# Embedding tower on one core: table rests through PSUM, block 0's ids by matmul, picks four tables ahead, last exchange in long rows

**Trace summary.** One profiled execution on the slowest core, in us unless ns is written; L12 is line 12 of the kernel. 1 busy time (PEld: TensorE's weight loads), 2 busy tenths in 40 slices (PEclk: granted clock), 3 DMA queues, 4 the chain that ended last, 5 costly groups with the idle time before them and its releaser, 6 DMA issues.

```text
span 369.3 us, 14367 instructions
## 1 busy us (share of the span) xinstructions
PE 329.5 (89%) x6258; PEld 311.0 (84%) x6258; DVE 235.5 (64%) x207; ACT 131.7 (36%) x286; POOL 251.9 (68%) x264
## 2 busy tenths in 40 slices
PE   0777476999999799999999999999999999998777
PEld 0666466998999698999989999999999999997766
DVE  4899546995469454796549763995479664960131
ACT  2365151342334223433334432343344333343212
POOL 6888777777777777777777777777777777770000
PEclk9999998999999899999999999999999999999989
DMA  6999723863446623565346733574457534611410
GB/s 177 268 272 258 170 84 101 174 151 82 104 100 162 114 69 89 140 135 111 84 109 163 124 78 85 142 147 101 92 127 143 108 87 104 167 55 27 66 41 0
DMA packets 53929, 44.42 MB, mean 120 GB/s; under 512 B 33235, under 2 KB 48080, under 8 KB 53906
## 3 DMA queue, kind: packets, MB, share of 16 engines
q1 hardware_dynamic: 44100, 26.98, 33.1%
q0 software_dynamic: 8192, 16.79, 18.2%
q10 hardware_dynamic: 1614, 0.31, 0.5%
HBM read 38.08 MB, written 5.98 MB: 119 GB/s over the span
## 4 chain that ended last, share of the span: by engine, by line
PE 72%; POOL 17%; issue 6%; DMA 4%; DVE 0%; ACT 0%; ACTq 0%; POOLq 0%
POOL rows L349 17%; PE ring_m L389 16%; PE ring_m L390 15%; PE gram L421 12%; PE ring_t L401 7%; PE ring_m L428 5%; PE ring_m L429 4%; PE ring_m L430 4%; DMA rows<-in_tbl,ids_all 3%; PE mlp L428 3%; PE mlp L429 2%; PE mlp L430 2%; DMA ids_all<-in_row_ids 0%; PE ring_t L428 0%; PE ring_t L429 0%
## 5 line engine op out<-in xcount | busy, mean ns | idle before, releaser
L349 POOL DMA_INDIRECT rows<-in_tbl,ids_all x256 | 251.0, 981 | 79.1 <-issue 74.4
L725 DVE TENSOR_TENSOR onehot<-idb,numbers 125x2048 fp32r<-125x2048 int32 (+1 forms) x88 | 184.7, 2134 | 33.0 <-PE ring_m L390 30.1
L389 PE MATMUL ring_m<-onehot,tab_hi 125*128 125x256 f32 x656 | 168.8, 295 | 15.3 <-DVE tab_lo L772 10.1
L390 PE MATMUL ring_m<-onehot,tab_lo 125*128 125x256 f32 x656 | 163.3, 287 | 0.0
L389 PEld LDWEIGHTS ring_m<-onehot,tab_hi 125*128 125x128 f32 x656 | 128.6, 196 | 16.7 <-issue 16.4
L390 PEld LDWEIGHTS ring_m<-onehot,tab_lo 125*128 125x128 f32 x656 | 128.7, 196 | 0.0
L555 ACT COPY et<-ring_t 128x512 f32<-128x512 f32 x64 | 42.2, 660 | 73.9 <-PE ring_t L401 73.7
L421 PE MATMUL gram<-et 128*27 128x27 f32 x4096 | 55.0, 195 | 7.9 <-issue 6.8
L421 PEld LDWEIGHTS gram<-et 128*27 128x27 f32 x4096 | 45.9, 107 | 18.7 <-issue 8.9
L401 PE MATMUL ring_t<-ident,rows 128*128 128x128 f32 x256 | 40.8, 282 | 10.8 <-DMA rows<-in_tbl,ids_all 10.0
L549 ACT COPY et<-ring_m 128x256 f32<-128x256 f32 x80 | 27.9, 410 | 51.7 <-PE ring_m L390 50.6
(11 more groups left out here) (70 smaller groups left out, 244.8 us busy)
## 6 DMA issues: line engine op xcount, KB each, us to landing
idb<-in_col_ids SPq DMA_DIRECT2D x80, 128.0 KB
scratch<-zc SPq DMA_DIRECT2D x28, 182.2 KB
stage<-in_tbl SPq DMA_DIRECT2D x10, 448.0 KB
rows<-in_tbl,ids_all POOLq DMA_INDIRECT x256
z<-scratch SPq DMA_DIRECT2D x16, 117.0 KB
dense_x<-in_r_dense_x SPq DMA_DIRECT2D x8, 128.0 KB
stage<-in_W_top SPq DMA_DIRECT2D x3, 256.0 KB
z<-scratch SPq DMA_DIRECT2D x7, 104.0 KB
```

Source lines behind the costliest of these rows:

```text
L349: pool.indirect_dma_start(out=rows[:, t, k, :], out_offset=None, in_=tables[f], in_offset=bass.IndirectOffsetOnAxis(ap=ids_all[:, b, t, k: ...
L389: nc.tensor.matmul(out, tab_hi[0:ROWS, FIRST[j] + k, :], chosen[:, k - c, :], start=(k == 0), stop=False)
L390: last = nc.tensor.matmul(out, tab_lo[0:ROWS, FIRST[j] + k, :], chosen[:, k - c, :], start=False, stop=(k == CHUNKS[j] - 1))
L725: nc.vector.tensor_tensor(unit_slots(i).rearrange("p n (s r) -> p n s r", r=WIDE), ids, row, ALU.is_equal).then_inc(onehot_ready, 1)
```

**Starting point.**

| what | value |
|---|---|
| median of 3 runs | 370.02 us (368.94 to 371.36) |
| the profiled execution | 371.08 us, its span 369.3 us |
| PE busy | 329.5 us (89%) |
| POOL busy | 251.9 us (68%) |
| DVE busy | 235.5 us (64%) |
| ACT busy | 131.7 us (36%) |

**Reference program.**

```python
e = jnp.stack([tbl_0[ids[:, 0]], ..., tbl_25[ids[:, 25]]], axis=1)     # (2048, 26, 128)
combined = jnp.concatenate([e, r_dense_x[:, None, :]], axis=1)         # (2048, 27, 128)
z = jnp.einsum('bfd,bgd->bfg', combined, combined)[:, TRIU_I, TRIU_J]  # (2048, 351)
h = jnp.concatenate([z, r_dense_x], axis=1)
h = jnp.maximum(h @ W_top1 + b_top1, 0.0)
h = jnp.maximum(h @ W_top2 + b_top2, 0.0)
y = h @ W_top3
```

**Change tried.**

- Block 0's ids come in one DMA over ten partitions, and a matmul with a broadcast column of the identity spreads a table's ids over the partitions of a PSUM bank; the other blocks load them broadcast as before.
- ScalarE makes a second rounded copy of each table unit in two PSUM banks, and VectorE takes the rest from that copy, in two halves, instead of from `tab_hi` in SBUF.
- TensorE picks the first four tables of a block in the block before: two among the products, chunk by chunk, two behind them. The transposes of the second half all move among the products, and all 24 MLP terms of the block before are dealt among them, three to a piece; in the last block 16 terms go ahead of the last four pieces. The weights are loaded and split later.
- The last block's products go to another scratch by half and quarter, in rows of 32 times 27 values, and come back in pieces of 32 values a row to `z_last`, which lies in the one-hots' memory. The second half is shared by the queues of SP and ACT. The last layer of block 6 goes behind the first layer of block 7.

```diff
+HALF_BANKS = [(i, h) for i, u in enumerate(TABLE_UNITS) for h in range((u[2] + 3) // 4)]
+LO_UPTO = [sum(1 for i, h in HALF_BANKS if i <= k) for k in range(NU)]
+NL = len(HALF_BANKS)
...
+    scratch_last = nc.dram_tensor("scratch_last", (TL, Q, F * F, G), fp32, kind="Internal").ap()
...
+        numbers_first = sb("numbers_first", [P, sum(sorted(set(CHUNKS))), WIDE])
...
+        z_last = nc.alloc_sbuf_tensor_at("z_last", [P, ZC, C], fp32, offset=onehot_place + 2 * 8 * C * 4)
...
+        spare = ps("spare", [P, 512])
+        numbers = spare[:, 0:sum(rowid) * WIDE].rearrange("p (n r) -> p n r", r=WIDE)
...
-        TURNS = {1: (0, 0), 3: (0, 1), 5: (0, 2), 7: (0, 3), 8: (1, 0), 9: (1, 1)}
+        AHEAD = 4
+        TURNS = {4: (0, 0), 5: (0, 1), 7: (0, 2), 9: (0, 3)}
+        TURNS_FIRST = {4: (0, 0), 5: (0, 1), 7: (0, 2), 8: (0, 3)}
+        NEXT_CHUNKS = [0, 2, 2, 2, 2, 2, 3, 3]
...
+        def ids_over_partitions(b, j):
+            if early(b, 1):
+                return spare[:, C:2 * C] if j % 2 else mlp[:, 0:C]
+            return idb[:, j % IDB, :]
+        def half_bank(i, h):
+            j, c, n = TABLE_UNITS[i]
+            first, m = FIRST[j] + c + 4 * h, min(4, n - 4 * h)
+            return slice(first, first + m), slice(4 * h * D, (4 * h + m) * D), gram[h][0:ROWS, 0:m * D]
...
+            if last_block(b):
+                return zc_last[:, t, :, GS * u:GS * (u + 1)]
...
+        def store_last(queue, t, q, written):
+            queue.dma_start(scratch_last[t, q].rearrange("(i j) s -> i (j s)", j=F),
+                            zc_last[32 * q:32 * q + F, t].rearrange("p j s -> p (j s)")).then_inc(written, 16)
+        def load_last(queue, t, q, k):
+            base = scratch_last[t, q].offset
+            n = min(ZI, F - 1 - ZI * k)
+            c = q * TL * G + t * G
+            src = bass.AP(scratch_last.tensor, base + (28 * ZI * k + 1) * G, [[28 * G, n], [G, ZD], [1, G]])
+            queue.dma_start(z_last[0:n * ZD, k, c:c + G], src).then_inc(last_loaded[k], 16)
+            if k == ZC - 1:
+                src = bass.AP(scratch_last.tensor, base + 14 * G, [[28 * G, ZD], [1, G]])
+                queue.dma_start(z_last[ZROWS - ZD:ZROWS, k, c:c + G], src).then_inc(last_loaded[k], 16)
...
+            sp.dma_start(ids_first[:, :], col_ids[:, 0:C]).then_inc(ids_first_loaded, 16)
...
+            def last_exchange():
+                sp.wait_ge(products_copied, g_use(NB - 1, 0, GU - 1) + 1)
+                for q in range(Q):
+                    store_last(sp, 0, q, last_written[0])
+                sp.wait_ge(onehot_used, (NB - 1) * NU + UNITS_UPTO[NT - 2])
+                sp.wait_ge(last_written[0], Q * 16)
+                for k in range(ZC):
+                    for q in range(Q):
+                        load_last(sp, 0, q, k)
+                sp.wait_ge(products_copied, NB * TL * GU)
+                for q in range(Q // 2):
+                    store_last(sp, 1, q, last_written[1])
+                sp.wait_ge(last_written[1], Q // 2 * 16)
+                for k in range(ZC):
+                    for q in range(Q // 2):
+                        load_last(sp, 1, q, k)
...
+            def spread_ids(j):
+                if j >= 2:
+                    pe.wait_ge(onehot_ready, UNITS_UPTO[j - 2])
+                nc.tensor.matmul(ids_over_partitions(0, j), ident[0:NT, j:j + 1].broadcast_to([NT, P]), ids_float[:, :],
+                                 start=True, stop=True).then_inc(ids_spread, 1)
...
             def one_block(b):
                 behind = not early(b, 1)
-                share = 1 if last_block(b) else (L1_TERMS + L2_TERMS) // (2 * TL * GU)
-                for j in range(1, STEPS):
-                    if j in TURNS:
-                        transpose_rows(b, *TURNS[j])
+                for j in range(AHEAD, STEPS):
+                    if turn(b, j):
+                        transpose_rows(b, *turn(b, j))
                     pick_rows(b, j)
                 if behind:
                     wait_for_layer1(b - 1)
+                dealt = 0
                 for n in range(2 * TL * GU):
-                    if n in (2, 3):
+                    if not last_block(b):
+                        for c in range(sum(NEXT_CHUNKS[:n]), sum(NEXT_CHUNKS[:n + 1])):
+                            pick_chunks(b + 1, c // 8, c % 8, 1)
+                        share = 3
+                    else:
+                        share = [3, 3, 3, 3, 4, 0, 0, 0][n]
+                    if behind:
+                        mlp_terms(b - 1, dealt, share)
+                        dealt += share
+                    products(b, n // (2 * GU), n // 2 % GU, n % 2)
+                    if n < TU:
                         transpose_rows(b, 1, n)
+                if last_block(b):
+                    mlp_terms(b - 1, dealt, L1_TERMS + L2_TERMS - dealt)
+                else:
+                    for j in range(2, AHEAD):
+                        pick_rows(b + 1, j)
                     if behind:
-                        mlp_terms(b - 1, share * n, share)
-                    products(b, n // (2 * GU), n // 2 % GU, n % 2)
-                if last_block(b):
-                    mlp_terms(b - 1, share * 2 * TL * GU, L1_TERMS + L2_TERMS - share * 2 * TL * GU)
-                else:
-                    pick_rows(b + 1, 0)
-                if behind:
-                    layer3(b - 1)
-            pick_rows(0, 0)
+                        layer3(b - 1)
+            pe.wait_ge(ids_float_ready, 1)
+            for j in range(2):
+                spread_ids(j)
+            for j in range(AHEAD):
+                pick_rows(0, j)
             one_block(0)
             pe.wait_ge(weights_loaded, 2 * 16)
             with pe.Fori(1, NB - 1) as b:
...
-            wait_for_layer1(NB - 1)
+            wait_for_dense(NB - 1)
             for i in range(ZC + 1):
                 for o in range(H1 // P):
                     layer1(NB - 1, o, i)
+            layer3(NB - 2)
...
+                for k, (unit, h) in enumerate(HALF_BANKS):
+                    if unit == i:
+                        chunks, cols, bank = half_bank(i, h)
+                        if i == 0:
+                            act.wait_ge(banks_cleared, len(gram))
+                        else:
+                            act.wait_ge(lo_ready, HALF_BANKS.index((i - 1, h)) + 1)
+                        nc.scalar.copy(bank.bitcast(f32r), stage[0:ROWS, i % STAGES, cols]).then_inc(hi_spread, 1)
...
             def finish(b):
                 behind = not early(b, 1)
+                copy_transposed(b, 1, 0)
                 if behind:
                     relu1(b - 1, 0)
+                copy_products(b, 0, 0)
+                copy_transposed(b, 1, 1)
+                if behind:
+                    relu1(b - 1, 1)
                 copy_transposed(b, 1, 2)
-                copy_products(b, 0, 0)
+                if behind:
+                    relu1(b - 1, 2)
+                copy_products(b, 0, 1)
                 copy_transposed(b, 1, 3)
                 if behind:
-                    relu1(b - 1, 1)
-                    relu1(b - 1, 2)
-                copy_products(b, 0, 1)
-                if behind:
                     relu1(b - 1, 3)
-                    round_dense(b)
+                else:
+                    weight_hi(0)
                 copy_products(b, 1, 0)
                 if behind:
+                    round_dense(b)
+                else:
+                    weight_hi(1)
+                if behind and not last_block(b):
                     relu2(b - 1)
                 copy_products(b, 1, 1)
-                if behind:
-                    copy_y(b - 1)
...
+            def last_exchange():
                 act.wait_ge(products_copied, NB * TL * GU)
-                for q in range(Q):
-                    if not on_sp(b, TL - 1, q):
-                        store_products(act, b, TL - 1, q)
-            def last_z(b):
-                act.wait_ge(l2_full, b * L2_UNITS)
-                act.wait_ge(scratch_written, (b + TL) * Q * 16)
-                load_z(act, ZC - 1)
-            def finish_last(b):
-                copy_transposed(b, 1, 2)
-                copy_products(b, 0, 0)
-                copy_transposed(b, 1, 3)
-                relu1(b - 1, 0)
-                copy_products(b, 0, 1)
-                copy_products(b, 1, 0)
-                relu1(b - 1, 1)
-                copy_products(b, 1, 1)
-                last_transfers(b)
-                relu1(b - 1, 2)
-                relu1(b - 1, 3)
-                round_dense(b)
-                relu2(b - 1)
-                last_z(b)
-                copy_y(b - 1)
+                for q in range(Q // 2, Q):
+                    store_last(act, 1, q, last_written[2])
+                act.wait_ge(onehot_used, NB * NU)
+                act.wait_ge(last_written[2], Q // 2 * 16)
+                for k in range(ZC):
+                    for q in range(Q // 2, Q):
```

(146 more changed lines are left out.)

98 lines of the change are left out of this document (52 added, 46 removed).

**After the run.** Change in run time: +2.4%.

The changed kernel takes 378.75 us (median of 4 runs, 376.94 to 380.74), the kernel before 369.62 us over the same session: ratio 1.0241, 95% interval 1.0168 to 1.0314. It is slower by 2.4%. The profiled execution took 376.94 us, the shortest of the four; its span is 375.1 us against 369.3 us.

The account below looks back on a forecast made before the run. TensorE was taken to bound the repeated blocks, with GpSimd's gathers just beside it. From 370 us, 6 (head), 3 (middle) and 4 (tail: 3 and 1) came off, giving 357 us; range 351 to 362.5 us.

Parts of the forecast that it names:

- low end of the forecast range: Whole kernel: 351 us, if all the idle time of the head is gained and the tail is shorter by 6 us.
- Tail: 3 us: After the last product copy: z loads start some 3 us sooner with their own place and long store rows; 3 us.
- held by layer 2: Tail: z loads start only at 352.45 us because layer 2 of the block before shares z's memory.
- The prediction's own way to a slower kernel: Eight z loads per queue take 6 us, tail grows 4 us, head gains nothing: 374 us; slower by over 1%: 0.03.
- Tail: 1 us from layer terms: End of the kernel: layer terms placed better among the last products save 1 us.
- Head: 6 us of 8.8 us of idle TensorE: Behind block 0's picks: four tables' picks of block 1 fill idle stretches of 4.7 and 4.1 us; 6 us counted.
- Repeated blocks: forecast unchanged: Repeated blocks: TensorE busy nearly all of 41 us, gathers taking 40 us beside it; no gain was counted for them generally.
- Gathers: Head: some seven gathers beside table subtractions fall from 1.77 to 0.95 us; about 6 us of the gather queue.
- middle: Block from 103 to 144 us: earlier gathers stay ahead of a TensorE 6 us earlier, removing idle time; 3 us.

**Why the prediction was wrong.**

The change was forecast at 357 us and measured 378.75 us, 2.4% slower than before. The main cause that it became slower is the last block's exchange: its first half comes back in 16 loads of short rows that SyncE issues one behind the other, about 0.74 us for a full one and 12.3 us in all, and SyncE's share of the second half waits behind them for 8 us. Without those 16 loads (which leaves out half of that block's products) the kernel took 371.75 us, ratio 1.0027 (0.9989 to 1.0065), level with the kernel before. The gain that was forecast failed elsewhere, in the head: block 1 ended 6.0 us later than before, not 6 us earlier. (The low end of the forecast range, 351 us, is 1 us below its own terms: 370 less 8.8, 3 and 6 is 352.)

- **Tail: 3 us were forecast from a z with a place of its own and long rows on the store.** Measured: the first z is rounded 13.8 us behind the last product copy instead of 9.2 us. Two steps failed. First, the loads were said to be "held by layer 2" of the block before: they started when layer 2 ended, but the stores landed at nearly the same time. With the old rows and a place of z's own, so without that hold, the loads still started 6.3 us behind the copies (6.4 us before). Two events that end together do not show which one holds. The long rows themselves do help: with both queues storing the same bytes at once, the loads started 4.3 us behind the copies in long rows and 6.3 us in rows of 128 B, which is 2 of the 3 us. Second, the loads were counted for the second half alone, eight on each queue; the 16 of the first half on the same queue were left out. The prediction's own way to a slower kernel, which ended at 374 us, had the right mechanism, the issue time, and a tail longer by 4 us (4.6 us measured), but not these loads.
- **Tail: 1 us from layer terms ahead of the last products.** The step from the first of them to the last product copy grew from 14.3 to 17.6 us, about as much as the layer matmuls and transposes moved into it take. Spread as before they gave 378.21 us, no difference that can be told, so this term is not settled.
- **Head: 6 us of 8.8 us of idle TensorE.** The idle time was filled, and lost again. From 40 to 62 us TensorE is busy for 3.8 us more, from 62 to 103 us for 3.2 us less. In between it waits 3.6 us at 66 to 70 us for the fourth one-hot of block 1, which stands behind the weights' rests on VectorE, and those behind ScalarE's copies among the products. After that wait the picks come every 0.21 us instead of 0.12 us: from 70.2 to 76 us the granted clock is 0.50, the lower of TensorE's two levels (1.2 and 2.4 GHz). The step that failed is "VectorE has to deliver their one-hots first, so I count 6 us": it took off 2.8 us for the delivery of four tables' one-hots and did not look where VectorE's order puts the fourth. With that one-hot ahead of the weights' rests the step from the last copy of block 0 to that of block 1 fell from 46.1 to 42.3 us. But the gain did not come: with the old exchange and the ids' loads put ahead (below) as well, block 1 still ended 0.7 us later than before, with some 3.8 us of the next block's picks done by then (an estimate). What else holds the head stays open. The prediction's way to a slower kernel had a head without gain, but from ScalarE's added table copies; here VectorE waited for ScalarE's copies of the weights.
- **Repeated blocks: forecast unchanged.** They got a wait of their own. VectorE reaches the ninth table as its ids land, since those are loaded behind the product stores. Blocks 3 to 6 take 40.35 us each, 40.15 us before, so this cost under 1 us in all; but with the ids ahead of the stores the blocks take 39.5 us each, less than before, and the kernel 375.94 us, ratio 1.0129 (1.0081 to 1.0177). The trace of before gave no such wait for ids in its repeated blocks; which wait a new order makes has to be looked for at each queue.
- **Gathers and middle: the gathers right, the middle right in its number only.** Beside the table subtractions they fell from 1.77 to 0.95 us, the last one ends 6.8 us earlier, and the block that had stood waiting for gathers went from 44.2 to 40.5 us (3 us forecast). The forecast was for a TensorE that comes 6 us earlier, though, and it came 6 us later, which by itself gives the gathers time. With the old exchange, the one-hot and the ids' loads all put right it came about as early as before, and that block took 39.2 us; a TensorE 6 us earlier was never tested. The Trainium skill, "SBUF — State Buffer", section "SBUF: two separate sides", says that VectorE and GpSimd share a port pair under an exclusive lock, which a VectorE operation with two SBUF inputs can hold; this trace agrees (1.77 us with both inputs in SBUF, 0.95 us with one in PSUM). That the subtractions are now also half as long does not explain it: in the kernel before, gathers beside the comparisons, which take 2.27 us with one input in PSUM, took 0.95 us.

With the old exchange, the fourth one-hot ahead of the weights' rests and the ids ahead of the stores, the kernel took 366.07 us, ratio 0.9898 (0.9859 to 0.9936). So the change with these three orders put right is worth about 1% over the kernel before. In the traces the lead comes mostly from the block that had waited for gathers (39.2 instead of 44.2 us). Whether the ids' order alone would speed up the kernel before was not tried. The single gains of the exchange put back (375.37 us), of the one-hot (375.23 us) and of the ids (375.94 us) are not resolved by their intervals; the left-out loads and the three together are. The profiled execution shows 5.8 of the 9.1 us between the medians; how the rest divides no trace here tells.

**What to carry to other kernels.**

Price a DMA on the queue that issues it: count all issues that stand ahead of the one that matters, times the issue time in the trace, before bytes and row lengths. When two events end together, like a layer and a store, name both as possible holds, and count a gain only if both are moved. Work moved ahead needs all its suppliers moved ahead too (here the one-hots and the ids): check for each new wait which engine's order, and which queue's, now comes last.

**What the runs showed of the hardware.**

A load of 117 rows of 128 B (15 KB) takes SyncE's queue about 0.74 us, as much as one of 117 rows of 1 KB (two took 1.53 us in the kernel before): the issue time did not follow the bytes. The Trainium skill, "DMA: Bandwidth & Descriptors", section "Issuing engines are not separate DMA queues", calls the time to start a DMA on the sequencer "usually small relative to the DMA itself"; here it was not small: such a load landed 2.2 us after its issue began (359.44 to 361.64 us), of which the issue took about 0.74 us, and 16 issues in a row took 12.3 us.

Stores in rows of 128 B held the loads behind them back by 6.3 us from the copy, with two stores on each of two queues (352.24 to 358.50 us, with the old exchange). Stores of the same bytes in rows of 3.4 KB (27 times 32 values) did so by 4.3 us (356.64 to 360.90 us, without the first half's loads). In the changed kernel, where the two queues stored one after the other, it was 2.7 us from the start of SyncE's stores (355.87 to 358.62 us).
